# A tridiagonal reduction with its products, gains and sign counts rearranged, and a written-out loop of trips

**Trace summary.** How to read it: one execution, slowest core, us unless ns; L and a number is a source line. 1 busy time by engine, 2 the same in 40 slices (tenths; PEclk the granted TensorE clock), 3 DMA queues, 4 the chain that set the end, 5 groups by cost and what they waited for, 6 DMA issues and landing times.

```text
span 1328.2 us, 24216 instructions
## 1 busy us (share of the span) xinstructions
PE 1079.3 (81%) x6225; PEld 889.4 (67%) x6225; DVE 987.5 (74%) x4609; ACT 807.5 (61%) x2954; POOL 401.2 (30%) x1534
## 2 busy tenths in 40 slices
PE   6888888777756773999787999787999787999785
PEld 5666666666654652689666689666689566689564
DVE  7888888888867996555779555778556779556777
ACT  4555555555542331577686677786677786677785
POOL 4777777777772000111111111111111101111201
PEclk9999999999999656999988999988999989999887
DMA  5000000000000242200000200000200000000001
GB/s 134 1 1 1 1 1 1 1 1 1 1 1 1 80 128 62 64 1 1 1 1 22 76 1 1 1 1 26 73 1 1 1 1 25 9 1 1 1 1 32
DMA packets 45239, 25.48 MB, mean 19 GB/s; under 512 B 1921, under 2 KB 44066, under 8 KB 45090
## 3 DMA queue, kind: packets, MB, share of 16 engines
q1 hardware_dynamic: 45090, 23.81, 6.5%
HBM read 15.42 MB, written 8.39 MB: 18 GB/s over the span
## 4 chain that ended last, share of the span: by engine, by line
PE 35%; DVE 12%; ACT 9%; issue 3%; POOL 1%; DVEq 0%; POOLq 0%; ACTq 0%
PE P L1205 12%; PE P L1153 6%; PE P L1213 6%; PE P L1158 2%; ACT x L1307 2%; ACT S L1375 2%; DVE stats L1414 2%; PE P L1267 2%; DVE S L1486 2%; DVE top L1491 1%; DVE t L1504 1%; PE P L1222 1%; PE P L1251 1%; POOL t L1141 1%; ACT t L1355 1%
## 5 line engine op out<-in xcount | busy, mean ns | idle before, releaser
L1134 POOL TENSOR_TENSOR rstd<-variance,minus_half 128x4 f32<-128x4 f32 x64 | 64.5, 1008 | 433.8 <-DVE variance L1424 433.8
L1205 PE MATMUL P<-t,WihT 128*128 128x128 f32 (+1 forms) x832 | 119.4, 290 | 11.0 <-POOL t L1141 11.0
L301 PE MATMUL tailP<-ident_tail 128*128 128x128 f32 (+63 forms) x254 | 87.7, 443 | 47.1 <-DVE ident_tail L418 46.0
L1213 PE MATMUL P<-step_h,WhhT 128*128 128x128 f32 (+2 forms) x768 | 123.4, 304 | 0.0
L1327 ACT ACTIVATE gate_i<-P,half_bias 128x128 f32<-128x128 f32 (+3 forms) x160 | 69.2, 433 | 89.0 <-PE P L1213 65.0
L1205 PEld LDWEIGHTS P<-t,WihT 128*128 128x128 f32 x832 | 109.9, 191 | 14.5 <-POOL t L1141 13.8
L1213 PEld LDWEIGHTS P<-step_h,WhhT 128*128 128x128 f32 x768 | 108.9, 191 | 4.5 <-DVE step_h L1457 0.7
L306 PE MATMUL productP<-M,ident_tail 128*128 128x127 f32 (+63 forms) x254 | 87.2, 440 | 30.1 <-DVE M L432 29.6
L301 PEld LDWEIGHTS tailP<-ident_tail 128*128 128x128 f32 x254 | 63.6, 311 | 71.2 <-DVE ident_tail L418 69.9
L1141 POOL COPY t<-HT 128x504 f32<-128x504 f32 (+1 forms) x32 | 31.9, 996 | 251.6 <-DVE HT L1457 234.8
L1375 ACT ACTIVATE S<-S,ntop 128x128 f32<-128x128 f32 x256 | 98.6, 390 | 0.0
(11 more groups left out here) (332 smaller groups left out, 3153.2 us busy)
## 6 DMA issues: line engine op xcount, KB each, us to landing
x_here<-x SPq DMA_DIRECT2D x16, 256.0 KB, 3.0
xin<-x SPq DMA_DIRECT2D x16, 256.0 KB, 3.1
feature_products<-made SPq DMA_DIRECT2D x16, 256.0 KB, 2.4
xw<-feature_products SPq DMA_DIRECT2D x16, 256.0 KB, 3.4
out<-y SPq DMA_DIRECT2D x16, 256.0 KB, 2.3
W<-L_gnn_W SPq DMA_DIRECT2D x3, 64.0 KB
Wqkv<-L_gnn_W SPq DMA_DIRECT2D x1, 192.0 KB
Wg<-L_gnn_Wg SPq DMA_DIRECT2D x2, 64.0 KB
```

The source lines that it names most:

```text
L301: pe.matmul(tailP[:, now:N + 1], tails, ident_tail[:, now:N + 1], start=True, stop=True).then_inc(tail_row_ready, 1)
L1134: nc.gpsimd.tensor_tensor(rstd[s][:], variance[s][:], minus_half[:], ALU.pow).then_inc(S_("rstd_ready"), 1)
L1205: last = pe.matmul(place, c["WihT"][:, p - 1, gate * H:(gate + 1) * H], sources(s, p, t), start=bank not in fresh, stop=not t, skip_group_ ...
L1213: last = pe.matmul(gate_place(s, p, t, gate), c["WhhT"][:, p - 1, gate * H:(gate + 1) * H], step_h[s][:, 0:G * windows(p)], start=False, s ...
```

**Old kernel.**

| what | value |
|---|---|
| median of 3 runs | 1329.01 us |
| the profiled execution's own time | 1329.98 us |
| its span, first to last instruction | 1328.2 us |
| PE busy (matmuls) | 1079.3 us, 81% |
| DVE busy | 987.5 us, 74% |
| ACT busy | 807.5 us, 61% |
| POOL busy | 401.2 us, 30% |
| mean granted TensorE clock, share of full | 0.934 |

**Reference program.**

```python
deg = A.sum(0) + A.sum(1) - diag(A); L = diag(deg) - A
L_norm = deg**-0.5 [:, None] * L * deg**-0.5 [None, :]
_, U = eigh(L_norm)                                  # 128x128
x = layernorm(x + U @ (relu(U.T @ x @ W1 + b1) @ W2 + b2))
x = layernorm(x + gnn_with_lstm_windows(x, adj))     # windows of 1 to 4 rows
x = layernorm(x + graph_attention(x))
x = layernorm(x + masked_self_attention(x))          # 4 heads
```

**Change tried.** M times the tail is made as a column first and as a row after it. `open_gain` moves from GpSimd to ScalarE, which also makes `unit_tail`; the product with the column (`Q`) stands ahead of the dot product (`COEF`). Tau is the inverse of the divisor itself, betas, gains and reflectors are written where they are kept, and the sign's size comes from ScalarE. GpSimd counts the signs of eight minors at once, and the last two minors and signs are made by VectorE. There are 126 reflections for 127. The loop over trips is written out in Python on every engine. Some constants and the choice of an eigenvector's sign change as well.

```diff
 LEVELS = 7
...
+            def subtract_diagonal(b):
+
+                many = CUTS[b + 1] - CUTS[b]
+                pool.wait_ge(diag_kept, b + 1)
+                c.step(nc.gpsimd.tensor_tensor(apart[b % 2][:, 0:many, :], grid[:, None, :].to_broadcast([N, many, SHIFTS]),
+                                               D[:, CUTS[b]:CUTS[b + 1], None].to_broadcast([N, many, SHIFTS]), ALU.subtract))
...
-                part = c.done(nc.gpsimd.tensor_tensor(weighted[:], grid[:], here, ALU.subtract))
-                c.done(nc.gpsimd.tensor_tensor(minor(m + 1), minor(m - 1), nE2[:, m - 1:m].to_broadcast([N, SHIFTS]), ALU.mult))
-                c.until(part)
-                c.step(nc.gpsimd.tensor_tensor(weighted[:], weighted[:], minor(m), ALU.mult))
-                c.step(nc.gpsimd.tensor_tensor(minor(m + 1), minor(m + 1), weighted[:], ALU.add))
-
-            def count_sign(m):
-
-                c.step(nc.gpsimd.tensor_tensor(agree[:], minor(m + 1), minor(m), ALU.mult))
-                c.step(nc.gpsimd.tensor_scalar(agree[:], agree[:], 0.0, None, ALU.is_gt))
...
+                c.done(nc.gpsimd.tensor_tensor(weighted[:], here, minor(m, chunk), ALU.mult))
+                c.step(nc.gpsimd.tensor_tensor(minor(m + 1, chunk), minor(m - 1, chunk), nE2[:, m - 1:m].to_broadcast([N, SHIFTS]),
+                                               ALU.mult))
+                c.step(nc.gpsimd.tensor_tensor(minor(m + 1, chunk), minor(m + 1, chunk), weighted[:], ALU.add))
...
+            def count_signs(chunk, part):
+                polynomials = minors[chunk % 2]
+                if part == 0:
+                    c.step(nc.gpsimd.tensor_tensor(agree[:], polynomials[:, 1:CHUNK + 1, :], polynomials[:, 2:CHUNK + 2, :], ALU.mult))
+                if part == 1:
+                    c.step(nc.gpsimd.tensor_scalar(agree[:], agree[:], 0.0, None, ALU.is_gt))
+                if part == 2:
+                    c.step(nc.gpsimd.tensor_tensor(votes[:], votes[:], agree[:], ALU.add))
...
             def reflect(k, remaining, parity):
                 now = k + 1
                 pool.wait_ge(tail_ready, now)
                 nc.gpsimd.tensor_tensor(open_tail[:], tail, below[:, now:now + 1], ALU.mult).then_inc(open_tail_ready, 1)
...
                 for m in minors_of_step(k):
                     next_minor(m)
-                pool.wait_ge(inverses_ready, now)
-                nc.gpsimd.tensor_tensor(open_gain[:], inverses[:, 1:2], below[:, now:now + 1],
-                                        ALU.mult).then_inc(open_gain_ready, 1)
-                if k in CUTS[1:]:
-                    square_edges(CUTS.index(k) - 1)
-                for m in minors_of_step(k):
-                    count_sign(m)
-                    if m < N - 8:
+                    if m < N - CHUNK:
                         keep_size(m)
-                if now in CUTS:
-                    take_diagonal(CUTS.index(now) - 1)
+                    if m >= CHUNK and m % CHUNK < 3:
+                        count_signs(m // CHUNK - 1, m % CHUNK)
...
             every_reflection(reflect)
-            for m in range(minors_of_step(REFLECTIONS - 1)[-1] + 1, N):
-                next_minor(m)
-                count_sign(m)
-                if m == N - 4:
-                    take_diagonal(len(CUTS) - 2)
-                    square_edges(len(CUTS) - 2)
+            c.wait()
+            pool.sem_inc(coarse_ready, 1)
...
                 pe.wait_ge(matrix_ready, now)
+                pe.matmul(product_colP[:, 0:1], M[:], tail, start=True, stop=True).then_inc(product_col_ready, 1)
                 pe.matmul(productP[:, remaining], tails, M[:, remaining], start=True, stop=True).then_inc(product_ready, 1)
-                pe.matmul(product_colP[:, 0:1], M[:], tail, start=True, stop=True).then_inc(product_col_ready, 1)
 
                 pe.wait_ge(v_ready, now)
-                reflector = v_col[:, 0:1].to_broadcast([N, N])
+                reflector = reflectors[:, k:k + 1].to_broadcast([N, N])
...
+                nc.scalar.activation(sizes[:, parity:parity + 1], tailP[:, now:now + 1], ACT.Abs).then_inc(size_ready, 1)
...
+                beta, gain, unit = betas[:, k:k + 1], gains[:, k, 0:1], gains[:, k, 1:2]
                 act.wait_ge(beta_ready, now)
+                act.wait_ge(inverses_ready, now)
+                nc.scalar.activation(open_gain[:], below[:, now:now + 1], ACT.Copy, scale=unit).then_inc(open_gain_ready, 1)
+                act.wait_ge(open_tail_ready, now)
+                nc.scalar.activation(unit_tail[:], open_tail[:], ACT.Copy, scale=unit).then_inc(unit_tail_ready, 1)
                 act.wait_ge(matrix_ready, now)
-                nc.scalar.activation(col(BETA_M), M[:, now:now + 1], ACT.Copy, scale=col(BETA)).then_inc(beta_m_ready, 1)
-                nc.scalar.activation(E[:, k:k + 1], col(BETA), ACT.Copy, scale=-1.0).then_inc(edges_ready, 1)
+                nc.scalar.activation(col(BETA_M), M[:, now:now + 1], ACT.Copy, scale=beta).then_inc(beta_m_ready, 1)
                 act.wait_ge(v_ready, now)
-                act.wait_ge(gain_ready, now)
-                nc.scalar.activation(col(NGV), v_col[:], ACT.Copy, scale=col(NTAU)).then_inc(scaled_ready, 1)
-                act.wait_ge(scaled_ready, now)
-                nc.scalar.activation(col(NGV_NORM), col(NGV), ACT.Copy, scale=norm).then_inc(scaled_norm_ready, 1)
-                nc.scalar.activation(reflectors[:, k:k + 1], v_col[:], ACT.Copy)
-                nc.scalar.activation(gains[:, k:k + 1], col(NTAU), ACT.Copy, scale=-1.0).then_inc(stored, 1)
+                nc.scalar.activation(col(GV), reflectors[:, k:k + 1], ACT.Copy, scale=gain).then_inc(scaled_ready, 1)
...
                 now = k + 1
                 after = k + 2
-                square, v_row = row_square[parity][:, N:N + 1], row_square[parity][:, remaining]
+                v_row = row_square[parity][:, remaining]
                 first = row_square[parity][:, now:now + 1]
+                beta, gain, reflector = betas[:, k:k + 1], gains[:, k, 0:1], reflectors[:, k:k + 1]
+                norm = divisors[parity][:, 1:2]
 
 
                 v.wait_ge(row_copied, now)
-                sign = signs[:, k:k + 1]
-                norm = divisors[parity][:, 1:2]
-                t.done(V.scalar_tensor_tensor(col(ABS), first, -1.0, first, ALU.mult, ALU.max))
-                prepared = t.done(V.tensor_scalar(sign, first, 0.0, 2.0, ALU.is_ge, ALU.mult))
+                signed = t.done(V.tensor_scalar(col(SIGN), first, 0.0, 2.0, ALU.is_ge, ALU.mult))
+                v.wait_ge(size_ready, now)
                 v.wait_ge(norm_ready, now)
-                t.until(prepared)
-                divided = t.done(V.scalar_tensor_tensor(divisors[parity][:, 0:1], col(ABS), norm, square, ALU.add, ALU.mult))
-                V.scalar_tensor_tensor(col(BETA), sign, 1.0, norm, ALU.subtract, ALU.mult).then_inc(beta_ready, 1)
+                divided = t.done(V.scalar_tensor_tensor(divisors[parity][:, 0:1], sizes[:, parity:parity + 1], norm, norm, ALU.add, ALU.mult))
+                t.until(signed)
+                V.scalar_tensor_tensor(beta, col(SIGN), 1.0, norm, ALU.subtract, ALU.mult).then_inc(beta_ready, 1)
                 t.until(divided)
-                V.reciprocal(inverses[:], divisors[parity][:]).then_inc(inverses_ready, 1)
+                V.reciprocal(gains[:, k, :], divisors[parity][:]).then_inc(inverses_ready, 1)
                 v.wait_ge(beta_ready, now)
-                V.scalar_tensor_tensor(v_col[:], ident[:, now:now + 1], col(BETA), tail, ALU.mult, ALU.add).then_inc(v_ready, 1)
-                whole_row = t.done(V.tensor_tensor(first, first, col(BETA), ALU.add))
+                opened = t.done(V.tensor_tensor(first, first, beta, ALU.add))
+                V.scalar_tensor_tensor(reflector, ident[:, now:now + 1], beta, tail, ALU.mult, ALU.add).then_inc(v_ready, 1)
                 v.wait_ge(inverses_ready, now)
-                V.scalar_tensor_tensor(col(NTAU), inverses[:, 0:1], -1.0, norm, ALU.mult, ALU.mult).then_inc(gain_ready, 1)
-                t.done(V.scalar_tensor_tensor(col(NKB), inverses[:, 0:1], -1.0, col(BETA), ALU.mult, ALU.mult))
-
-
-                v.wait_ge(product_ready, now)
-                t.until(whole_row)
-                t.done(V.tensor_tensor_reduce(out=scrap[:, remaining], in0=productP[:, remaining], in1=v_row, scale=inverses[:, 0:1], scalar=0.0,
-                                              op0=ALU.mult, op1=ALU.add, accum_out=col(COEF)))
+                t.done(V.scalar_tensor_tensor(col(KB), gain, 1.0, beta, ALU.mult, ALU.mult))
                 v.wait_ge(product_col_ready, now)
                 v.wait_ge(open_gain_ready, now)
-                t.step(V.scalar_tensor_tensor(col(Q), product_colP[:, 0:1], open_gain[:], spark[:, after:after + 1],
+                t.done(V.scalar_tensor_tensor(col(Q), product_colP[:, 0:1], open_gain[:], spark[:, after:after + 1],
```

(126 more changed lines are left out.)

57 lines of the change are left out of this document (31 added, 26 removed).

**After the run.** The edit saved 1.7% of the run time.

The changed kernel took 1304.26 us (median of 4 runs, 1303.01 to 1305.51) beside 1328.33 us before: a ratio of 0.9825, with a 95% interval of 0.980 to 0.985, or 20 to 27 us less. Its profiled execution took 1303.53 us, with a span of 1301.6 us and a mean granted clock of 0.938 of full (0.934 before).

The account below looks back on a forecast made before the run. The prediction took the time as a sum of stages on one core, with too little overlap to hide a change. Savings of 4 + 12 + 8 + 8 = 32 us off 1329 gave 1298 us, between 1283 and 1313 in 8 of 10.

Parts of the forecast that it names:

- Waits for GpSimd: Tridiagonal stage: VectorE waits 14.3 us in 23 places for an opened gain behind GpSimd's polynomial work; 12 us taken back.
- The reordered step: Reciprocal to tail: a 0.24 us link goes, ScalarE delays about as much; 0 to 0.1 us a step, 4 us.
- the way to a slower kernel: ScalarE pair and M's row product delay tail 0.3 us in 126 steps, trips return nothing: 1340 us; slower chance 0.04.
- The stage's end: Tridiagonal stage's end: GpSimd's late minors (about 7.6 us) and one step go, 4 us of operations follow; net 8 us.
- The written-out trips: Layers' loop: 3.0 us without shown cause at a back edge, two edges, plus entry and exit; 8 us saved.

**Why the prediction was right.**

The measured 1304.3 us lies in the forecast's range of 1283 to 1313 us, 6 us above the predicted 1298 (its terms add up to 32 us, which from 1329 gives 1297). The changed kernel is faster because VectorE no longer waits for an operand that GpSimd made late. Moving that one 128x1 operation (the opened gain) to ScalarE alone in the kernel before took the time to a ratio of 0.9884, 13 to 18 us less, and the excess of long steps over their neighbours from 26.4 to 9.3 us. By terms:

- Waits for GpSimd, taken as 12 us from moving the gain and counting eight signs at once: right in kind, too small. The excess fell by 19.8 us (26.4 to 6.6). The two measures overlap: the gain moved alone left 9.3 us of excess, and the changed kernel with the gain back on GpSimd 15.7 us, of which 9.1 us stand in its last five steps. That kernel took 1305.5 us, no longer than the changed one, since its plain step is 0.04 us shorter. The prediction took its 14.3 us from the idle time that the view of waits puts down to this pair, and then a part of that. In one such step VectorE idled 0.47 us ahead of the operation that needs the gain, while the step took 3.59 us beside 2.97 us of the one before it; the periods of the steps hold all of it.
- The reordered step, taken as a gain of 4 us: wrong in sign. The prediction held that the link saved between dot product and tail pays, and a little more, for the ScalarE operations ahead of it. A plain step (the median of steps 26 to 50) became 0.10 us longer (2.93 to 3.03 us), about 13 us over the stage. Before, the dot product started while the gain was being made, and Q, the product with the column, came last; after, Q stands first and waits for the gain (23.7 us in 114 places), and the dot product comes after both. Of the time from reciprocal to tail, 0.94 us before and 1.11 us after in one step, 0.91 us is reached with both old orders in the changed kernel, which runs in 1280.5 us. TensorE's order back alone gave nothing (1303.5 us), VectorE's alone 8.3 us (1295.9 us). The prediction did name this delay as the way to a slower kernel, at 0.3 us a step, three times what came; its 1340 us for that case doesn't follow from its own terms, which give 1329 + 38 - 12 - 8 = 1347 us.
- From the tail to the next reciprocal the change shortened the step by 0.04 us (1.92 to 1.88 us, medians of 25 steps), probably since the divisor no longer waits for two VectorE operations; it would have been 0.12 us (1.80 us), had the absolute value not been put ahead of the root on ScalarE: the root first gave 1295.1 us.
- The stage's end, taken as 8 us with the missing step: right. From the last tail to the search it went from 12.55 to 6.65 us, and the step is worth 2.6 us: 8.5 us. Its parts were too small on both sides, which partly cancelled: the operations that remain after the last tail were estimated at 4 us, and 6.65 us passed.
- The written-out trips, taken as 8 us: right in size. Alone they gave a ratio of 0.9946, 5 to 9 us. The two edges between trips give 2.6 and 2.7 us, and the exit, which the prediction counted in, 0.0 us; the 2.3 us less inside the trips are no more than two executions of the same trips differ. The changed kernel's trace is also 3.1 us shorter in the last trip, which was written out before the change too: there the granted clock was 0.914 before and 0.939 after. Another trace with the hardware loop has those 3.1 us less as well, so they are not shown to come from the change.

The Trainium skill's page "Runtime: NRT & Kernel Launch", section "Instruction fetch mechanics", says that a taken branch to a target outside the instruction window has to fetch it before execution goes on, and gives this as one reason why kernels prefer full unrolling. The trace agrees as far as it goes: 2.95 us without a cause in the chain of waits at a back edge, no such piece at the loop's exit, none over 0.04 us at that place in the written-out code. That it is the fetch, and not other work of the loop, no run here separates. One other thing at the back edge is ruled out as its cause, a load of ScalarE's activation table (1.28 us) that the written-out code doesn't make: it starts 0.57 us after VectorE has gone on.

Together: 13 us lost in the plain step, 19.8 us won from the waits, 8.5 us at the end and 7 us in the trips, some 22 us of the 24 measured. The forecast came near by luck in part: the term with the wrong sign (17 us off) and the term that was too small (8 us) partly cancelled. Not settled is what the edges' 2.6 us are made of. Not run alone were the second ScalarE operation (the opened tail), the new form of tau and the minors moved to VectorE.

**What to carry to other kernels.**

Price a late operand by the periods of the steps that have it and of those that don't, not by the idle time in one row of waits: 14.3 us in the row was 19.8 us in the periods. When an operand moves to another engine, put what doesn't need it ahead of what does: the same operations in the order that fills the wait were worth 24 us here, and the two orders alone 0 and 8 us, so changes of order on two engines should be tried together. An operation on a path of short dependent operations can cost in every step, even where it is only ahead of the critical one in its queue: the absolute value ahead of the root cost 0.07 us, 126 times.

**What the hardware showed that was not expected.**

- A back edge of the loop over trips cost 2.6 to 2.7 us, its exit 0.00 us. At each back edge ScalarE also loaded an activation table (1.28 us), mostly while it would have waited anyway; with the trips written out it doesn't. Why it is loaded wasn't looked for.
- The last trip took 3.1 us more in two of three traces with the hardware loop, at a granted clock of 0.914, than in the third, at 0.947.
- A 128x1 product took 0.19 to 0.25 us on GpSimd and 0.29 us on ScalarE, and still moving it to ScalarE alone was worth 13 to 18 us: ScalarE stood idle until the operand came in 124 of the steps.
- With the sign counts left out, two steps in each sixteen stayed some 0.3 us longer than their neighbours (of steps 39 to 60, those of 3.24, 3.24, 3.19 and 3.17 us among such of 2.82 to 2.93). That is most of the remaining excess of 8.3 us. In step 39 the time stands in VectorE's idle time ahead of the divisor (0.46 us, where the step before has 0.10), in step 44 ahead of the dot product (0.38 us for 0.01), though the operands were done as early as in the neighbours; what holds it there is open.
